# An adaptive-norm attention and mixture-of-experts block: the first expert units moved between the last router steps

### What does this kernel compute?

```python
x = x + ga * attn_ref(layernorm(x) * (1 + ca) + sa)      # causal, 16 heads, q and k layer-normed
h = layernorm(x) * (1 + cb) + sb
probs = softmax(h @ router_w)                            # 8 experts
gate, idx = max(probs), argmax(probs)
pos = cumsum(one_hot(idx)) * one_hot(idx) - 1            # place of a token with its expert, up to 256
rows = x of each expert, gathered by (idx, pos)
y = relu(rows @ w1 + b1) @ w2 + b2
out = x + gb * gate * y put back at its token
```

### What does the change do?

The fourth router stage's counts move from unit 138 to 134, its exponential from unit 136 to 133, and its two scatters, which stood behind the last mask, between the masks of units 137 and 140. After the attention TensorE and VectorE work on units 0 to 3 between the steps of the fifth stage; VectorE numbers the first rows before the last division. Units 0 and 1 are rectified and scaled by VectorE alone. Unit 7 is finished before unit 8 begins, and the numbering of the second half's rows stands there. The result ring has eight places instead of four, the outputs of odd units lie in `psV` instead of `psM`, the turned rows in one place instead of two, and only the second half's results wait for the fifth stage's own write of `out`.

```diff
...
           (118, 3, "turn"), (120, 3, "project"), (122, 2, "counts"), (124, 3, "rstd"), (126, 3, "centre"),
-          (127, 3, "modulate"), (128, 3, "turn_h"), (130, 3, "logits"), (138, 3, "counts")]
+          (127, 3, "modulate"), (128, 3, "turn_h"), (130, 3, "logits"), (134, 3, "counts")]
     ORDER = [(stage, step) for _, stage, step in AT if step not in ("rstd", "centre")] + [(STAGES - 1, step) for step in STEPS]
...
     assert B == 2 and NT == 8 and len(SIDE) == len(AT) + SIDES and not set(TOKENS_AT) & set(SIDE)
-    ROUTER_EXP = {n + 6: stage for n, stage, step in AT if step == "logits"}
-    SCATTERS = {n: 1 for n in (80, 81, 82, 83, 108, 109, 110, 111, 130, 131, 132, 133)}
+    ROUTER_EXP = {n + (3 if stage == STAGES - 2 else 6): stage for n, stage, step in AT if step == "logits"}
+    SCATTERS = {n: 1 for n in (80, 81, 82, 83, 108, 109, 110, 111, 130, 131, 132, 133, 137, 138)}
...
     GROUP = E // 2
-    NY = 4
+    NY = 8
+    EARLY = 2
     ZERO_FIRST, ZERO_UNITS = 24, 2
...
             "p (b f c) -> p b f c", b=2, f=FC)
-        ye = sq[:, 0, :].rearrange("p (y d) -> p y d", y=NY)
-        yw = gsign[:, :, :, :].rearrange("p b i d -> p (b i) d")
+        ye = sq[:, :, :].rearrange("p i (y d) -> p (i y) d", d=D)
+        yw = qkf[:, :, :].rearrange("p i (y d) -> p (i y) d", d=D)
         b2b = xn
...
         f_o = sem("f_o")
+        f_l = sem("f_l")
...
                 sp.dma_start(out[b].rearrange("(t p) d -> p t d", p=P)[:, t0:t0 + count, :],
-                             xt[:, first:first + count, :]).then_inc(f_o, 16)
+                             xt[:, first:first + count, :]).then_inc(f_l if r == STAGES - 1 else f_o, 16)
...
                 scatter(t)
-            pool.wait_ge(f_o, 16 * STAGES)
+            pool.wait_ge(f_o, 16 * (STAGES - 1))
             for n, (half, e) in enumerate(UNITS):
+                if n == E:
+                    pool.wait_ge(f_l, 16)
                 pool.wait_ge(x_i, n // GROUP + 1)
...
             for n, (half, e) in enumerate(UNITS):
+                if n < EARLY:
+                    continue
                 act.wait_ge(x_i, n // GROUP + 1)
...
                     dve.wait_ge(h_mm, 2 * (n - 1))
-                V.tensor_copy(xeT[:, n % 2, :], psO[n % 2][:, 0:P]).then_inc(x_cp, 1)
+                V.tensor_copy(xeT[:, n % 2, :], (psV if n == 1 else psO[1])[:, 0:P]).then_inc(x_cp, 1)
...
                         divide(TOKENS_AT[m])
-            divide(NR - 1)
-            wait_for_last = read_flag(dve, late, "late")
-            for step in STEPS:
-                router(STAGES - 1, step)
-                if step == "modulate":
-                    with dve.If(wait_for_last == 0):
-                        number(0)
-                if step == "turn_h":
-                    with dve.If(wait_for_last == 0):
-                        take(0)
-                        take(1)
-            with dve.If(wait_for_last != 0):
-                for group in range(2):
-                    dve.wait_ge(x_d[group], 16)
-                    add_last(group)
-                number(0)
-                take(0)
-                take(1)
+            def rectify(n, chunks):
+                e = UNITS[n][1]
+                for f in chunks:
+                    dve.wait_ge(h_mm, 2 * n + f // 2 + 1)
+                    if n >= 2:
+                        dve.wait_ge(y_mm, n - 1)
+                    ins = V.tensor_scalar(hid[:, n % 2, f, :], psS[n % 2][:, f // 2, P * (f % 2):P * (f % 2) + P],
+                                          b1c[:, f, e:e + 1], 0.0, ALU.add, ALU.max)
+                if chunks[-1] == FC - 1:
+                    ins.then_inc(h_v, 1)
...
                     dve.wait_ge(y_d[n % NY], 16 * (n // NY))
-                link(V.tensor_tensor(ye[:, n % NY, :], (psN, psM)[n % 2][:, 0:D], b2b[:, e, :], ALU.add))
+                link(V.tensor_tensor(ye[:, n % NY, :], (psN, psV)[n % 2][:, 0:D], b2b[:, e, :], ALU.add))
                 V.tensor_tensor(ye[:, n % NY, :], ye[:, n % NY, :], yw[:, n % NY, :], ALU.mult).then_inc(y_cp, 1)
...
                 half, e = UNITS[n]
-                dve.wait_ge(w_a, n + 1)
+                if n < EARLY:
+                    link(V.tensor_scalar(yw[:, n % NY, :], modr[:, 0, 3, :], xe[:, half, e, D + 1:D + 2], None,
+                                         ALU.mult))
+                else:
+                    dve.wait_ge(w_a, n + 1 - EARLY)
                 link(V.scalar_tensor_tensor(out=yw[:, n % NY, :], in0=modr[:, 1, 3, :],
...
-            for n, (half, e) in enumerate(UNITS):
-                if n % GROUP == 1 and n // GROUP + 1 < 2 * SPE:
-                    number(n // GROUP + 1)
-                if 2 <= n + 1 < len(UNITS):
+            dve.wait_ge(c_f2, 1)
+            wait_for_last = read_flag(dve, late, "late")
+            with dve.If(wait_for_last == 0):
+                number(0)
+            divide(NR - 1)
+            with dve.If(wait_for_last == 0):
+                take(0)
+                take(1)
+            router(STAGES - 1, "turn")
+            with dve.If(wait_for_last == 0):
+                rectify(0, (0, 1, 2, 3))
+            router(STAGES - 1, "project")
+            router(STAGES - 1, "modulate")
+            with dve.If(wait_for_last == 0):
+                rectify(1, (0, 1))
+            router(STAGES - 1, "turn_h")
+            with dve.If(wait_for_last == 0):
+                rectify(1, (2, 3))
+                take(2)
+            router(STAGES - 1, "logits")
+            with dve.If(wait_for_last == 0):
+                rectify(2, (2, 3))
+                take(3)
+            router(STAGES - 1, "counts")
+            with dve.If(wait_for_last != 0):
+                for group in range(2):
+                    dve.wait_ge(x_d[group], 16)
+                    add_last(group)
+                dve.wait_ge(f_l, 16)
+                number(0)
+                take(0)
+                take(1)
+                rectify(0, (0, 1, 2, 3))
+                rectify(1, (0, 1, 2, 3))
+                take(2)
+                rectify(2, (2, 3))
+                take(3)
+            number(1)
+            factor(0)
+            finish(0)
+            factor(1)
+            finish(1)
+            factor(2)
+            for n in range(3, len(UNITS)):
+                if n == E + 1:
+                    number(3)
+                if n + 1 < len(UNITS) and n + 1 != E:
                     take(n + 1)
-                dve.wait_ge(h_mm, 2 * n + 2)
-                if n >= 2:
-                    dve.wait_ge(y_mm, n - 1)
-                for f in range(2, 4):
-                    ins = V.tensor_scalar(hid[:, n % 2, f, :], psS[n % 2][:, 1, P * (f - 2):P * (f - 1)],
-                                          b1c[:, f, e:e + 1], 0.0, ALU.add, ALU.max)
-                ins.then_inc(h_v, 1)
+                rectify(n, (2, 3))
                 factor(n)
-                if n >= 1:
+                if n != E:
                     finish(n - 1)
+                if n == E - 1:
+                    finish(n)
+                    number(2)
+                    take(E)
             finish(len(UNITS) - 1)
...
                 else:
-                    pe.wait_ge(x_cp, n - 1)
-                T_.transpose(psO[n % 2][:, 0:P], xe[:, half, e, 0:D], ident[:, :]).then_inc(x_T, 1)
+                    pe.wait_ge(x_cp, n)
+                T_.transpose((psV if n == 1 else psO[1])[:, 0:P], xe[:, half, e, 0:D], ident[:, :]).then_inc(x_T, 1)
...
                 else:
-                    pe.wait_ge(h_a, n - 1)
+                    if n >= 2 + EARLY:
+                        pe.wait_ge(h_a, n - 1 - EARLY)
                     pe.wait_ge(h_v, n - 1)
...
+            def outputs(n):
+                e = UNITS[n][1]
+                if n >= EARLY:
+                    pe.wait_ge(h_a, n + 1 - EARLY)
+                pe.wait_ge(h_v, n + 1)
+                if n >= 2:
+                    pe.wait_ge(y_cp, n - 1)
+                for f in range(FC):
+                    ins = T_.matmul((psN, psV)[n % 2][:, 0:D], hid[:, n % 2, f, :], w2s[:, e, D * f:D * f + D],
+                                    start=(f == 0), stop=(f == FC - 1))
+                ins.then_inc(y_mm, 1)
...
             wait_for_last = read_flag(pe, late, "late")
-            for step in STEPS:
-                if step != "modulate":
-                    fill(STAGES - 1, step)
-                if step == "turn_h":
-                    with pe.If(wait_for_last == 0):
-                        rows_T(0)
-                        rows_T(1)
-                if step == "logits":
-                    with pe.If(wait_for_last == 0):
-                        hidden(0)
+            with pe.If(wait_for_last == 0):
+                rows_T(0)
+                rows_T(1)
+            fill(STAGES - 1, "turn")
+            with pe.If(wait_for_last == 0):
+                hidden(0)
+            fill(STAGES - 1, "project")
+            with pe.If(wait_for_last == 0):
+                hidden(1)
```

(39 more changed lines are left out.)

### Where does the old version spend its time?

How to read it: one execution, slowest core, us unless ns; L and a number is a source line. 1 busy time by engine, 2 the same in 40 slices (tenths; PEclk the granted TensorE clock), 3 DMA queues, 4 the chain that set the end, 5 groups by cost and what they waited for, 6 DMA issues and landing times.

```text
span 249.5 us, 7410 instructions
## 1 busy us (share of the span) xinstructions
PE 205.0 (82%) x2832; PEld 131.7 (53%) x2832; DVE 164.7 (66%) x581; ACT 170.8 (68%) x234; POOL 111.2 (45%) x193
## 2 busy tenths in 40 slices
PE   7669496979999849839697899999989729999960
PEld 3446143544445314314454457757757528999960
DVE  4999648327788674997644985655472466899860
ACT  5546876868997659935786798899999723344420
POOL 7704257460434203302556862373334210777783
PEclk9999769999999999997999999999999975999995
DMA  5943410224874222002245232244231043343342
GB/s 155 193 110 89 135 35 24 88 92 103 172 243 151 89 93 76 0 28 93 89 139 151 66 108 65 66 111 126 57 108 38 3 130 87 93 53 32 32 38 20
DMA packets 29491, 22.32 MB, mean 89 GB/s; under 512 B 3988, under 2 KB 27811, under 8 KB 29448
## 3 DMA queue, kind: packets, MB, share of 16 engines
q1 hardware_dynamic: 25624, 19.09, 27.4%
q0 software_dynamic: 3136, 2.41, 6.4%
q10 hardware_dynamic: 688, 0.26, 0.4%
HBM read 8.13 MB, written 5.34 MB: 54 GB/s over the span
## 4 chain that ended last, share of the span: by engine, by line
PE 54%; DVE 27%; issue 6%; ACT 5%; DMA 3%; POOL 2%; POOLq 1%; SPq 1%; DVEq 0%; ACTq 0%
PE psV L1537 19%; PE psS L1502 9%; PE psS L1621 6%; ACT pbuf L735 4%; PE psS L1703 3%; PE psM L1703 3%; PE psM L1567 2%; PE psM L1572 2%; PE psM L1562 2%; PE psM L1362 2%; PE psM L1547 2%; DVE var L813 2%; DVE qkf L981 2%; DVE res L986 1%; DMA xt<-in_L_attn_x 1%
## 5 line engine op out<-in xcount | busy, mean ns | idle before, releaser
L735 ACT ACTIVATE pbuf<-psS 128x1024 f32<-128x1024 f32 x144 | 137.0, 1037 | 32.3 <-PE psS L1502 25.1
L600 POOL TENSOR_SCALAR_AFFINE_SELECT pbuf<-pbuf 128x256 f32<-128x256 f32 x128 | 53.7, 442 | 86.7 <-ACT pbuf L735 85.1
L1537 PE MATMUL psV<-pbuf,vz 128*18 128x128 f32 (+1 forms) x1760 | 79.1, 312 | 9.7 <-DVE ots L1073 3.8
L1537 PEld LDWEIGHTS psV<-pbuf,vz 128*18 128x18 f32 x1760 | 45.4, 98 | 36.9 <-issue 23.9
L1502 PE MATMUL psS<-stack 64*128 64x256 bf16 (+3 forms) x480 | 46.7, 303 | 3.8 <-DMA stack<-parts 2.2
L1502 PEld LDWEIGHTS psS<-stack 64*128 64x128 bf16 x480 | 16.7, 95 | 25.8 <-ACT pbuf L735 12.0
L631 POOL DMA_INDIRECT out<-sq,back x16 | 24.9, 1559 | 6.7 <-issue 3.4
L755 ACT ACTIVATE qkn<-psS,b1c 128x128 f32<-128x128 f32 x32 | 10.0, 364 | 17.0 <-PE psS L1621 16.9
L1621 PE MATMUL psS<-xeT,stack 128*128 128x128 f32 x128 | 19.0, 296 | 0.1
L586 POOL DMA_INDIRECT dispatched<-h,slot x14 | 13.9, 994 | 9.2 <-DVE slot L1196 6.0
L1621 PEld LDWEIGHTS psS<-xeT,stack 128*128 128x128 f32 x128 | 17.3, 210 | 0.5 <-DVE xeT L1226 0.5
(11 more groups left out here) (211 smaller groups left out, 280.7 us busy)
## 6 DMA issues: line engine op xcount, KB each, us to landing
stack<-parts SPq DMA_DIRECT2D x90, 64.0 KB, 2.1
stack<-in_L_ffn_w SPq DMA_DIRECT2D x32, 128.0 KB
stack<-spare SPq DMA_DIRECT2D x8, 256.0 KB, 5.0
dispatched<-zeros SPq DMA_DIRECT2D x8, 132.0 KB, 2.5
dispatched_last<-zeros SPq DMA_DIRECT2D x8, 132.0 KB, 2.2
xe<-dispatched SPq DMA_DIRECT2D x4, 264.0 KB, 4.2
out<-xt SPq DMA_DIRECT2D x3, 256.0 KB, 3.7
stack<-dispatched_last SPq DMA_DIRECT2D x2, 264.0 KB, 3.1
```

Source lines behind the costliest of these rows:

```text
L600: ins = nc.gpsimd.affine_select(out=v, in_=v, compare_op=ALU.is_ge, fill=0.0, base=0, pattern=[[0, 2], [1, P]], channel_multiplier=-1)
L735: nc.scalar.activation(pbuf[n % NPB][:, :, :], psS[n % NPS][:, :, :], ACT.Exp).then_inc(s_exp, 1)
L1537: ins = T_.matmul(psV[r0:r0 + 2 * VW, c[0] * P:(c[0] + len(c)) * P], vz[:, b * NT + j, p // 4, p % 2 * 2 + g, z:z + 2 * VW], src[:, at[0]: ...
```

### How long did it take before?

| | |
|---|---|
| median of 3 runs | 256.38 us (253.14 to 257.13) |
| the profiled execution | 251.27 us, span 249.5 us |
| busy: TensorE, ScalarE, VectorE, GpSimd | 205.0, 170.8, 164.7, 111.2 us |
| last product of the attention ends | 197.40 us |
| expert units on TensorE | 207.2 to 241.3 us |
| mean granted TensorE clock, 197.4 to 205, 205 to 213.3, 213.3 to 226.6 us | 0.84, 0.53, 1.00 |

### What was expected?

ScalarE was taken to pace the attention's end, VectorE's wait for rows the division, TensorE the later units at 1.90 us each. Unit 4 +1.6, drain +2.2, backlog -1.4 gave +2.4, taken as +3: 259.4 us, range 254.5 to 263.5.

### What happened to the run time?

Change in run time: +3.0%.

The changed kernel took 260.4 us in the median of ten runs against 253.85 us for the kernel before, also of ten. By that ratio the changed kernel takes 1.030 times as long (95% interval 1.026 to 1.034). The measured time lies within the forecast's range of 254.5 to 263.5 us, 1.0 us from its 259.4. The outcome that the forecast held likeliest, a time within 2% of the kernel before, did not come.

A forecast was written before the change was run, and what follows sets the result against it.

The forecast's parts named there:

- The outcome that the forecast held likeliest: Whole kernel: time within 2% of the kernel before, chance 0.52; slower by over 2% had 0.35, faster 0.13.
- The stand of ScalarE: End of attention: ScalarE reaches the fourth stage's exponential 2.8 us earlier, stands about 1.9 us; attention ends that much later.
- The mask: End of attention: the second scatter delays unit 140's mask and the last value products by another 0.8 us, to about 200.2.
- The division: Start of the last router stage: VectorE waits for the experts' rows, dividing at about 202.0 instead of 199.08, 3 us late.
- The units between the steps: Division to unit 4: VectorE about 1.9 us more, TensorE's waits filled; unit 4 at about 218.6 instead of 217.06, 1.6 us lost.
- The forecast's other case: Early units: TensorE at full clock, VectorE finishing inside the router's waits, unit 4 5 us sooner than reckoned; about 253.5 us.
- The drain ahead of unit 8: Ahead of unit 8: finish 0.6, rows added and numbered 1.1, turn and copy 0.6; adds about 2.2 us.
- The 0.6 us that the forecast added for a falling clock: Whole sum: +2.4 us in the best ordered case, some more where the clock falls, so +3 taken.
- GpSimd's backlog: End of kernel: GpSimd's last issue came 1.4 us behind a backlog that the gap ahead of unit 8 absorbs; -1.4 us.

### Why the forecast held the time and missed the loss

**Main cause.** The last router stage begins with VectorE's division of the attention's sums, and this division started 4.49 us later than before (21.72 instead of 17.23 us after the third router stage's slots, that is, its tokens' places, are written, from which the events of all profiles are counted). The change puts the numbering of the first experts' rows on VectorE ahead of the division, and that numbering waits for a chain of counts, slots, scatter and read. VectorE takes its instructions in order, so the last router stage waits for rows that it does not need. Two runs show that the rows set it: with the scatters put back behind the masks the attention ended 2.23 us earlier and the division did not move (21.83 us against 21.72); with only the units' new place left and the attention undisturbed, VectorE stood 6.79 us for the rows and the division came at 23.50 us instead of 17.23. The Trainium skill, page "PSUM — Partial Sum Buffer", section "Engine vs sequencer instructions", says that "ScalarE/VectorE/GpSimdE queues are strict FIFO"; the trace agrees: in 6.0 of those 6.79 us the sums to be divided were there.

**A second wait right behind it.** The moves of the fourth stage's work made the attention's last sums late as well: VectorE's copy of them came at 19.70 us instead of 15.73. So without the numbering the division of the changed kernel would have started only about 0.5 us earlier, an estimate from the end of the products that it reads (203.49 us) and its start (204.04). No run took the numbering alone away from the changed kernel. But with the fourth stage's moves alone in the kernel before, where no numbering stands ahead of the division, it came 5.46 us later, about 1.5 us of it from value products at half clock. Each of the two waits alone costs most of the 4.49 us, and mending one leaves the other.

**The sum, from the profiles.** The division +4.49 us; from the division to the hidden product of expert unit 4 16.65 us instead of 17.98, -1.33; from there to the last output 27.40 instead of 24.28, +3.12; after it -0.15. Together +6.13 us from the slots to the end.

**The stand of ScalarE: right.** The forecast had 1.9 us, since the fourth stage's exponential was moved ahead of its input. The last exponential of the attention ended 16.71 us after the third stage's slots instead of 14.79, so 1.92. With the exponential put back the division came 1.68 us earlier, but only 0.14 us of that was left at the end; in that run TensorE had two stretches at a mean clock of 0.57 among the units.

**The mask: too small, and hidden here.** The forecast let the scatters, moved ahead of the last mask on GpSimd, delay it by 0.8 us. TensorE waited 2.30 us for it, because the counts, and with them the scatters, came later than reckoned. In the changed kernel the rows came later still, so that taking the mask's wait away gained nothing. It is not free everywhere: where only the fourth stage's moves were put into the kernel before, which numbers its rows after the modulate step, the division came 5.46 us later and the time rose by 3.4% (1.8 to 5.1).

**The division: 3 us forecast, 4.49 measured.** This is the term that was furthest off, though the forecast had the wait for the rows itself. It put the second scatter of the fourth stage 2.9 us earlier than before (at 196.8 instead of 199.74). Counted from the slots it came 1.74 us earlier (16.15 instead of 17.89 us). The forecast's own terms give that: the counts stand four attention units earlier, 3.7 us at 0.93 us a unit, and ScalarE's stand takes 1.9 us of it back, which leaves 1.8. The rows then landed 2.89 us after their request instead of the 2.4 forecast. From the second scatter's start to that request it is 2.4 us, of which the scatter itself takes 2.29. The Trainium skill, page "DMA: Bandwidth & Descriptors", section "Anatomy of one DMA — SWDGE (gpsimd) path", gives a DMA on this path a fixed cost of about 2.0 us, whatever its size; the 2.29 us here agree roughly. Moving the counts brings such a step forward, but no part of it gets shorter.

**The units between the steps: right in sum.** The forecast let the early units win 1.4 us between the division and unit 4: about 1.9 us more work on VectorE, against more won on TensorE, whose clock should fall less. They won 1.33. The clock did fall less (a mean of 0.90 over the stretch instead of 0.72). VectorE's busy time in the stretch grew by 0.96 us (13.99 instead of 13.03), so cost and gain were both smaller than reckoned, and TensorE still stood 2.17 us for the numbering of the next rows. The forecast's other case, 253.5 us with unit 4 five us sooner, is 253.8 by its own sum of +2.4 us and lies below its own range; unit 4 came 3.16 us later.

**The drain ahead of unit 8: a little small.** Finishing unit 7 before unit 8 begins was put at 2.2 us. TensorE's stretch from unit 4 to the last output grew by 3.12 us, and with the drain, the exponential and the scatters all undone it was 2.7 us shorter (24.72 instead of 27.40). The 0.6 us that the forecast added for a falling clock is not found: from unit 4 on the granted clock was 1.00.

**GpSimd's backlog: wrong.** The forecast took back 1.4 us, as if the gap ahead of unit 8 let GpSimd catch up. It did catch up (an idle of 2.66 us there), but the last two units' outputs end 1.0 us apart, after the last hidden product, and GpSimd starts an issue every 1.86 us; the lag is made anew. The last issue started 2.04 us after its input was ready, before 2.19. From the last output to the end it was 8.01 us, before 8.16.

So the forecast loss was 3 us and the measured one 6.55 (260.4 less 253.85): the division took 1.5 us more than forecast, the drain's stretch 0.9 and the backlog 1.25, less the 0.6 for the clock. That the time still came out 1.0 us from the forecast is luck: the forecast started from a median of 256.38 us of three runs, 2.5 us over that of ten.

**What stays open.** With the exponential, the scatters and the drain all undone the kernel still lost 2.63 us in its profile, and the rows account for the division's 3.01. From the division to the end it took 50.04 us against 50.42 in the kernel before, so the units' place itself is worth about 0.4 us by this estimate. Whether it would pay with the numbering behind the division was not tried.

### What carries over to other kernels?

Ahead of a filler on an in-order engine, ask when its data can arrive, not how long it runs: one instruction of 0.17 us, waiting for its rows, held up a stage by 3.0 and 6.3 us in the two runs in which the attention ended on time. A step that is moved forward to feed such a filler should be followed through every engine that it then stands in front of (here an exponential before its input, 1.9 us, and a scatter before a mask, 2.3 us). And a wait that looks large in a timeline may be worth nothing by itself: taking the mask's 2.3 us away left the division where it was, which the chain of waits had said. The wait on the chain may be worth little by itself too, when the next one ends half a microsecond before it: look for the second one before mending the first.

### What did the runs show of the hardware?

TensorE's clock after a short wait went either way. After 2.30 to 2.46 us without work ahead of the same 64 value products, these took 1.94 us in two profiles (with the change as it is, and with the exponential put back) and 3.41 and 3.58 us in two others (the fourth stage's moves alone, and no drain). The two lines below are of the changed kernel and of the last of these, each in its stretch behind the wait: bounds and length, then busy time and instructions of five engines, TensorE first. The granted clock is the third number from the end, and its levels are 1.2 GHz (0.50) and 2.4 GHz (1.00):

```profile
200.00:202.00 2.00, 1.94 (x64) 1.69 (x64) 0.00 (x0) 0.53 (x2) 0.00 (x0) 1.00 0.17 34
...
202.40:206.20 3.80, 3.58 (x64) 2.95 (x64) 0.04 (x1) 0.61 (x2) 0.00 (x0) 0.55 0.52 139
```

So a wait of this length can cost its own time and 1.5 to 1.6 us more behind it, and a single profile does not tell which.
